# Causal attention with score products on 64 rows of the array, in half-query chunks on three pairs of banks, the full heads' diagonal zeroed by GpSimd

**Trace summary.** One profiled execution on the slowest core, in us unless ns is written; L12 is line 12 of the kernel. 1 busy time (PEld: TensorE's weight loads), 2 busy tenths in 40 slices (PEclk: granted clock), 3 DMA queues, 4 the chain that ended last, 5 costly groups with the idle time before them and its releaser, 6 DMA issues. The chain is left out here.

```text
span 1285.8 us, 23066 instructions
## 1 busy us (share of the span) xinstructions
PE 1109.6 (86%) x8286; PEld 796.1 (62%) x8339; DVE 813.6 (63%) x2778; ACT 578.4 (45%) x862; POOL 89.3 (7%) x121
## 2 busy tenths in 40 slices
PE   4797767888988766999999767999999969999997
PEld 2475644555556555999999533444444348999996
DVE  6895576648634555666555689777887256555653
ACT  2454332452444333454544312666456745445441
POOL 5240210000000100000000100000000000000000
PEclk9898878999998886999999878999999999999999
DMA  4304051212004200000000050111100000000001
GB/s 123 75 2 135 1 151 38 40 35 46 3 5 134 66 1 1 1 1 1 1 2 1 25 147 3 28 28 27 28 19 11 3 1 1 1 1 1 1 2 34
DMA packets 36648, 39.26 MB, mean 31 GB/s; under 512 B 3506, under 2 KB 25903, under 8 KB 36491
## 3 DMA queue, kind: packets, MB, share of 16 engines
q1 hardware_dynamic: 35515, 37.00, 11.6%
q0 software_dynamic: 1024, 0.79, 0.3%
HBM read 26.18 MB, written 7.73 MB: 26 GB/s over the span
## 5 line engine op out<-in xcount | busy, mean ns | idle before, releaser
L1537 DVE SCALAR_TENSOR_TENSOR r_z<-ps,r_comb,r_z 128x128 f32<-128x128 f32 x512 | 159.5, 342 | 170.0 <-issue 136.9
L1312 PEld LDWEIGHTS ps<-e_w,r_ht 128*128 128x128 f32 x2048 | 247.7, 192 | 10.9
L1312 PE MATMUL ps<-e_w,r_ht 128*128 128x128 f32 x2048 | 248.5, 275 | 0.0
L1090 DVE TENSOR_REDUCE cb_mx<-ps 128x1 f32<-128x512 f32 (+3 forms) x384 | 191.7, 551 | 39.3 <-PE ps L887 37.7
L1312 PE MATMUL ps<-r_xs,e_w 128*128 128x512 f32 x768 | 212.8, 413 | 0.0
L1395 ACT ACTIVATE r_ht<-ps 128x1024 f32<-128x1024 f32 x128 | 129.7, 1023 | 178.5 <-PE ps L1312 176.6
L887 PE MATMUL ps<-ks,qs 125*128 125x512 bf16 (+4 forms) x672 | 177.4, 315 | 3.1 <-DVE ab_mx L1090 1.2
L1312 PEld LDWEIGHTS ps<-r_xs,e_w 128*128 128x128 f32 x768 | 137.9, 193 | 23.5
L887 PE MATMUL ps<-qs,ks 128*128 128x128 bf16 (+4 forms) x809 | 144.0, 270 | 7.7 <-DMA qs<-scratch_max 4.2
L887 PEld LDWEIGHTS ps<-ks,qs 125*128 125x128 bf16 x672 | 67.5, 102 | 42.1 <-DVE cb_mx L1090 13.6
L1054 ACT ACTIVATE cb_pt<-ps 128x1024 f32<-128x1024 f32 (+2 forms) x64 | 51.8, 810 | 89.7 <-PE ps L887 89.1
(11 more groups left out here) (319 smaller groups left out, 1605.3 us busy)
## 6 DMA issues: line engine op xcount, KB each, us to landing
f_w<-in_L_ffn_w SPq DMA_DIRECT2D x16, 512.0 KB, 7.5
qs<-scratch SPq DMA_DIRECT2D x96, 64.0 KB
ks<-scratch SPq DMA_DIRECT2D x96, 64.0 KB
scratch<-ab_mixed SPq DMA_DIRECT2D x8, 384.0 KB, 3.1
scratch<-cb_mixed SPq DMA_DIRECT2D x8, 384.0 KB, 3.1
ks<-fill SPq DMA_DIRECT2D x3, 640.0 KB
qs<-fill SPq DMA_DIRECT2D x3, 616.0 KB
x<-n_L_attn_a_hidden_states SPq DMA_DIRECT2D x4, 256.0 KB, 3.5
```

Source lines behind the costliest of these rows:

```text
L1090: dve.tensor_reduce(mx[:, gi % 2, c, h, q:q + 1], ps[:, bank, 0:n], AX.X, ALU.max).then_inc(a_used, 1)
L1312: mm = lambda o, l, r, a=True, z=True: pe.matmul(o, l, r, start=a, stop=z)
L1537: dve.scalar_tensor_tensor(z[:, ti, :], ps[:, 4 + k % 2, P * i:P * i + P], comb[:, n % 2, i, e // EG, e % EG:e % EG + 1], z[:, ti, :], ALU ...
```

**Starting point.**

| what | value |
|---|---|
| time, median of 3 (lowest, highest) | 1281.89 us (1279.37, 1284.19) |
| the profiled execution: its own time, its span | 1287.82 us, 1285.8 us |
| granted clock, mean over the span | 0.942 |
| busy over the span: TensorE, its weight loads | 1109.6 us (86%), 796.1 us (62%) |
| VectorE, ScalarE, GpSimd | 813.6 us (63%), 578.4 us (45%), 89.3 us (7%) |
| first attention, 160 to 184 us (projections, stacks) | TensorE 13.89, VectorE 15.05, ScalarE 11.56 |
| first attention, 184 to 352 us (maxima and exponentials) | TensorE 144.35, VectorE 112.13, ScalarE 61.81; clock 0.93 |
| last attention, 728 to 753 us (projections, stacks) | TensorE 16.09, VectorE 17.17, ScalarE 12.76 |
| last attention, 753 to 775 us (maxima alone) | TensorE 16.74, VectorE 21.97, ScalarE 0.00 |
| last attention, 775 to 1006 us | TensorE 215.64, VectorE 187.22, ScalarE 130.48; clock 0.99 |

**Reference program.**

```python
def _masks(seq_len):
    i = jnp.arange(seq_len)[:, None]
    j = jnp.arange(seq_len)[None, :]
    diff = i - j
    global_mask = diff < 0
    local_mask = (diff < 0) | (diff > WINDOW)
    return (global_mask, local_mask)

def _attend(q, k, v, mask):
    scores = jnp.einsum('bhqd,bhkd->bhqk', q, k) * HEAD_DIM ** (-0.5)
    scores = jnp.where(mask[None, None], -jnp.inf, scores)
    w = jax.nn.softmax(scores, axis=-1)
    return jnp.einsum('bhqk,bhkd->bhqd', w, v)
...
ctx_g = _attend(q[:, :NUM_GLOBAL], k[:, :NUM_GLOBAL], v[:, :NUM_GLOBAL], gmask)
ctx_l = _attend(q[:, NUM_GLOBAL:], k[:, NUM_GLOBAL:], v[:, NUM_GLOBAL:], lmask)
```

**Change tried.** Both attention stages are rebuilt. The stacks of an even and an odd head lie on rows 0 to 63 and 64 to 127, and each product contracts over 64 rows only (61 for the maxima), one per head, into the two banks of a pair; one reduction takes the maxima of both. The banks are three pairs in one ring (`SLOTS`), used in order by all kinds of work, with two single banks for the mixed values. A group's queries go in two halves (chunks): 16 turns in place of 8 per attention. The first batch goes lower half first, the second batch upper half first. The scratch in DRAM now holds all six rows of parts per head, and the ring of stacks has six places. The front (transpose, projection, split) runs in the same ring, the split by subtracting in PSUM. Masks are added by 64-row products from tables that GpSimd makes in the first expert stage; in the exponentials' form the full heads have no mask product: GpSimd zeroes the part above the diagonal in the exponentials, ahead of their product with the values. The small transfers of a turn move from GpSimd's queue to SyncE's. The schedule is made from modelled times of VectorE and ScalarE.

```diff
-ROW_MAX = P - 3
+HALF = P // 2
+ROW_MAX = HALF - 3
...
+N_TABLES = 31
...
+def attention_tables(pool, g):
+    for n, (table, value) in enumerate(((g.neg16, 0.0), (g.eye, 0.0), (g.mask_q, 0.0), (g.mask_k, 0.0), (g.win_q, 0.0), (g.win_q0, 0.0),
+                                        (g.win_k, 0.0))):
+        pool.memset(table[:], value).then_inc(g.tables_base, 1)
+    pool.wait_ge(g.tables_base, 7)
+    rows = [(g.neg16[:, :], ALU.not_equal, -1.0, 0, [[-1, P]], 1)]
+    for d in (-1, 0, 1):
+        e = d + 1
+        rows += [(g.eye[:, e, :], ALU.not_equal, 1.0, HALF * d, [[-1, P]], 1),
+                 (g.mask_q[:, e, :], ALU.is_ge, MASKED, HALF * d, [[-1, P]], 1),
+                 (g.mask_k[:, e, :], ALU.is_ge, MASKED, -HALF * d, [[1, P]], -1)]
+        two = lambda t, lo, n: t[:, e, lo:lo + 2 * n].rearrange("p (h q) -> p h q", h=2)
+        rows += [(two(g.win_q, 0, P + WINDOW), ALU.is_ge, MASKED, WINDOW + HALF * d, [[0, 2], [-1, P + WINDOW]], 1),
+                 (two(g.win_q, 0, P + WINDOW), ALU.is_ge, MASKED, -HALF * d, [[0, 2], [1, P + WINDOW]], -1),
+                 (two(g.win_q0, 0, P), ALU.is_ge, MASKED, HALF * d, [[0, 2], [-1, P]], 1),
+                 (two(g.win_q0, 0, P), ALU.is_ge, MASKED, WINDOW - HALF * d, [[0, 2], [1, P]], -1),
+                 (two(g.win_k, 0, P), ALU.is_ge, MASKED, -HALF * d, [[0, 2], [1, P]], -1),
+                 (two(g.win_k, 0, P), ALU.is_ge, MASKED, WINDOW + HALF * d, [[0, 2], [-1, P]], 1),
+                 (two(g.win_k, 2 * P, WINDOW), ALU.is_ge, MASKED, WINDOW - P + HALF * d, [[0, 2], [-1, WINDOW]], 1)]
+    assert len(rows) == N_TABLES
+    for k, (t, op, fill, base, pattern, cm) in enumerate(rows):
+        if k:
+            pool.wait_ge(g.tables_set, k)
+        pool.affine_select(out=t, in_=t, compare_op=op, fill=fill, base=base, pattern=pattern, channel_multiplier=cm).then_inc(g.tables_set, 1)
...
+        order = [1, 2, 0, 3] if windowed else list(range(NG))
+        chunks = [(NG * b + k, b, order[k], c) for b in range(B) for c in ((0, 1) if b == 0 else (1, 0)) for k in range(NG)]
+        is_win = lambda gr: windowed and gr * GH >= NGLOBAL
+        win_keys = lambda i: (P * i - WINDOW if i else 0, P * i + P)
+        def max_units(k):
+            gi, b, gr, c = chunks[k]
+            if is_win(gr):
+                return [("win", k, i) for i in range(4 * c, 4 * c + 4)] + [("turn", k)]
+            return [("max", k, pair, q, kc) for pair in range(GH // 2) for q in range(4 * c, 4 * c + 4)
+                    for kc in range(c + 1)] + [("turn", k)]
+        def exp_steps(k):
+            gi, b, gr, c = chunks[k]
+            if is_win(gr):
+                return [("win", k, i) for i in range(4 * c, 4 * c + 4)]
+            return [("all", k, kb, pair) for kb in range(4 * c + 4) for pair in range(2)]
...
+        schedule = [(ev[0], ev) for ev in front]
+        TURN_NS, PV_LAG, LATE_NS = 7500, 3, 1500
+        units = [u for k in range(len(chunks)) for u in max_units(k)]
...
+        while units or steps or late or behind:
+            if not steps and behind:
+                nstep += 1
+                catch_up()
+                continue
+            start_max, start_exp, start_late = 1e9, 1e9, 1e9
+            if units:
+                gi, c = chunks[units[0][1]][0], chunks[units[0][1]][3]
+                start_max = t_dve
+                if gi >= RING:
+                    start_max = max(t_dve, chunk_end[gi - RING] + 4000) if gi - RING in chunk_end else 1e9
+            if steps and steps[0][1] in turned_at:
+                start_exp = max(t_act, turned_at[steps[0][1]])
+            if late:
+                start_late = max(t_dve, late[0][0])
+            if start_late <= min(start_max, start_exp) and not spread:
+                ev = late.pop(0)[1]
+                schedule.append(("a" if ev[0] != "tat" else "tat", ev))
+                t_dve = start_late + (500 if ev[0] != "tat" else 0)
+                spread = bool(units) and len(units) > 8
+            elif start_max <= start_exp:
+                u = units.pop(0)
+                schedule.append(("a", u))
+                t_dve = start_max + max_cost(u)
+                if u[0] == "turn":
+                    turned_at[u[1]] = t_dve + TURN_NS
+                spread = False
+            else:
+                st = steps.pop(0)
+                k = st[1]
+                gi, b, gr, c = chunks[k]
...
+        bank_of = lambda slot: 2 * (slot % SLOTS)
+        cols = lambda half: slice(BANK * half, BANK * half + BANK)
+        rows_of = lambda odd, k: slice(HALF * odd, HALF * odd + k)
         block = ctx.enter_context(nc.Block())
...
+            def store(hx):
+                b, half = divmod(hx, 2)
+                for r in range(3):
+                    for w, which in ((0, Q_PARTS), (1, K_PARTS)):
+                        sp.wait_ge(part[r], 2 * hx + w + 1)
+                        for c in range(NPROD):
+                            if which[c] == r:
+                                sp.dma_start(scratch[b, w, :, HD * c:HD * c + HD, cols(half)],
+                                             parts[b][:, 2 * half + w, r, :]).then_inc(stored[hx], 16)
+            def stack(gi, half):
+                b, gr = gi // NG, order[gi % NG]
                 r = gi % RING
-                if gi >= RING:
-                    sp.wait_ge(scored, last_step[gi - RING])
-                for w, dst, which in ((0, qs, Q_PARTS), (1, ks, K_PARTS)):
-                    for c, part in enumerate(which):
-                        src = scratch[b, w, part, GH * HD * gr:GH * HD * gr + GH * HD, :].rearrange("(h d) s -> d h s", d=HD)
-                        sp.dma_start(dst[HD * c:HD * c + HD, r, :, :], src).then_inc(stacked[r], 16)
-            for j in range(4):
-                store(j)
...
+                if 2 * NG < k <= 2 * NG + 2 * NG - RING:
+                    later = RING + k - 2 * NG - 1
+                    sp.wait_ge(scored, last_step[later - RING] + 1)
+                    stack(later, 0)
+                    stack(later, 1)
+                sp.wait_ge(max_step, 3 * k + 3)
+                if k:
+                    sp.wait_ge(max_stacked, 32 * k)
+                sp.dma_start(scratch_max[k].rearrange("r p q -> p r q"), np3[:, k % 2, :, :]).then_inc(max_stored, 16)
+                sp.wait_ge(max_stored, 16 * k + 16)
+                by_head = scratch_max[k].rearrange("r (h o i) q -> o r h (i q)", o=2, i=4)
+                for odd in range(2):
+                    at = HALF * odd + ROW_MAX
+                    sp.dma_start(qs[at:at + 3, gi % RING, :, cols(c)], by_head[odd]).then_inc(max_stacked, 16)
+            sp.wait_ge(max_stacked, 32 * len(chunks))
...
+                if kind == "s" and rest[0] in masks:
+                    n, st = rest
+                    off = P * st[2] - BANK * chunks[st[1]][3]
+                    own = pts[n % PTS].rearrange("p (a c) -> p a c", a=2)[:, :, off:off + P]
+                    pool.wait_ge(exped, n + 1)
+                    pool.affine_select(out=own, in_=own, compare_op=ALU.is_ge, fill=0.0, base=0, pattern=[[0, 2], [1, P]],
+                                       channel_multiplier=-1).then_inc(masked, 1)
...
+            def slot_free(slot):
+                if slot < SLOTS:
+                    return
+                kind, count = user[slot - SLOTS]
+                if kind == "xt":
+                    pe.wait_ge(norm.t_ready, count)
+                elif kind == "proj":
+                    pe.wait_ge(part[2], count)
+                elif kind == "v":
+                    pe.wait_ge(v_ready, count)
+                elif kind == "a":
+                    pe.wait_ge(a_used, count)
+                elif kind == "tat":
+                    pe.wait_ge(att_ready, count)
+                else:
+                    pe.wait_ge(exped, count)
...
+            def mask(bank, at, table, pieces):
+                for n, (half, lo, hi) in enumerate(pieces):
+                    for odd in range(2):
+                        rows = rows_of(odd, HALF)
+                        mm(ps[:, bank + odd, at + lo:at + hi], g.eye[rows, 1 + half - odd, :], table[rows, 1 + half - odd, lo:hi],
+                           n == 0, True, skip_group_check=True)
...
+            def subtract(slot, hx, r):
+                b, half = divmod(hx, 2)
+                for w in range(2):
+                    pe.wait_ge(part[r], 2 * hx + w + 1)
+                    mm(ps[:, bank_of(slot) + w, :], g.neg16[:, :], parts[b][:, 2 * half + w, r, :], False, True,
+                       skip_group_check=True).then_inc(subtracted[r], 1)
...
+                    _, k, pair, q, kc = unit
+                    stack_ready(k)
+                    r = chunks[k][0] % RING
+                    n = min(BANK, P * (q + 1) - BANK * kc)
+                    diag = kc == q // 4
                     if diag:
-                        mm(ps[:, bank, n - P:n], g.ident16[:, :], g.mask_qk[:, :], True, True)
```

(161 more changed lines are left out.)

457 lines of the change are left out of this document (197 added, 260 removed).

**Outcome.** New time over old: 1.0236, so slower.

The changed kernel took 1314.66 us (median of 4 runs, 1309.54 to 1317.66) where the kernel before took 1283.04 us on the same chip (1279.37 to 1289.7). The ratio is 1.0236, with a 95% interval of 1.018 to 1.0292: slower, where 1218 us and faster had been forecast.

What follows compares the result with a forecast made beforehand. It took TensorE as the nearer limit before and VectorE as the limit after. Savings of 39 + 8 + 28 = 75 us, less 11 given back, make 64 us less: 1218 us, range 1182 to 1265 us.

Steps and rivals of the forecast that it cites:

- two 64-row products overlap: Last attention's score products hold TensorE about 120 us; if products of an even and an odd head overlap, that halves.
- the strongest way to slower: 64-row products do not overlap, TensorE's cost stays, extra turns and in-order slots add stalls: about 1300 us; slower 0.09.
- the 72 put down: Last attention's main stretch: TensorE's busy time falls by about 72 us to 144, and VectorE becomes the limit.
- VectorE's reductions shrink by 28 us: Last attention's main stretch: 192 fewer reductions, each with some 148 ns of fixed time, save VectorE 28 us.
- 187.2 - 28 + 9 + 16: Last attention's main stretch: VectorE's 187.2 us, reductions save 28, more turns return 9, hand-overs 16; 231 shrinks to about 192.
- GpSimd's selects are hidden: Last attention: score masks go to GpSimd, 504 ns for a select of that size, 64 us in 128 pieces, hidden.
- 17 us of DMA waits: First attention: 17 us added for DMA waits within its forecast of 140 us instead of 168.
- an allowance of 11 us: Whole kernel: 11 of the 75 us saved given back for slots in fixed order and doubled scratch writes.
- 16 us of bubbles for sixteen turns: Last attention's main stretch: hand-overs of twice as many turns of the maxima cost perhaps 16 us in bubbles.
- some 39 less: Last attention's main stretch: shrinks from 231 to about 192 us, counted as 39 in the sum.
- 8 had been put down for the half-size chunks: Last attention's tail of 44 us: shrinks by about 8 us through half-size chunks.
- 204 had been forecast: First attention: 112 - 14 + 9 + 16 plus 17 of DMA waits, 140 us instead of 168, counted as 28 saved.

**Why the prediction was wrong.**

It forecast 1218 us and faster; the kernel took 1314.66 us, 2.4% slower than before. The main cause is a small transfer on which the first score of each attention hangs: it stood 27.7 us in SyncE's order of work, and with that order alone changed the kernel took 1268.51 us. Step by step:

**That two 64-row products overlap was right.** This was the doubt named as the strongest way to slower, and it did not come about. In the changed kernel's timeline two products of 512 columns, on rows 0 to 63 and 64 to 127, end together 0.39 us after the first starts, as long as one took before (0.38 to 0.40 us):

```profile
908.18 0.39 PE L984 MATMUL ps<-ks,qs 61*128 61x512 bf16 x2 [0.58 <-DVE cb_mx L1244]
908.40 0.39 PE L984 MATMUL ps<-qs,ks 64*128 64x512 bf16 x2
```

The next pair starts 0.22 us later. TensorE's work did fall, but its busy time in the last attention by 39 us, from 291.2 to 252.1, and not by the 72 put down. The masks of the maxima are four small products now for each pair of heads, 57.7 us where there were 57.5, and a part of the rest ran at the lower clock (granted 0.86 there, 0.96 before). TensorE stayed busier than VectorE (252.1 us against 217.7), so VectorE did not become the limit.

**That VectorE's reductions shrink by 28 us was mis-sized.** It counted 148 ns for each of 192 fewer. One reduction does take that much more than its columns, but the next one starts before it ends, and the group's busy time fell from 191.7 us to 174.7, by 17.0. The sum for this stretch was also not what its terms give: 187.2 - 28 + 9 + 16 is 184 us, and 192 was written; no term stands for the other 8.

**That GpSimd's selects are hidden was right**: 406 ns each, and TensorE waited for one of them once, 0.4 us. With the mask put back as products and no select at all the kernel took 1317.73 us, the same within the intervals.

**The step that failed first was the start of the attention, which the sum did not look at, and it is the main cause of the slowdown.** It took the two small transfers of each turn, which bring the maxima to the scores, as unchanged, and put 17 us of DMA waits into the first attention and none into the last. But the diff moves them from GpSimd's queue to the end of SyncE's program, behind the second batch's 24 stores and the loads of all six stacks. The first turn of the last attention was ready at 766.1 us, and its transfer was issued at 793.7. TensorE stood at the score that needs it, 26.1 us there and 30.1 in the first attention, and VectorE and ScalarE with it, since all follow one list. With only the order of SyncE's transfers changed, so that each chunk's maxima leave as soon as they are due, the kernel took 1268.51 us: about 45 us less (46 by the medians, 43 by the ratios to the kernel before, measured beside each), and 1.0% faster than the kernel before (ratio 0.99, 0.9852 to 0.9947). The added writes to the scratch, which share an allowance of 11 us in the forecast, are in that run as well, so their volume is not what cost the 45 us. The Trainium skill, "DMA: Bandwidth & Descriptors", section "Anatomy of one DMA — SWDGE (gpsimd) path", says that a wait on a semaphore happens on the issuing sequencer ahead of dispatch, not in the DMA engines. The section is on transfers issued by GpSimd; the trace agrees for SyncE's as well, where the transfer stood 27.7 us from ready to issued behind what its program has ahead of it.

**The second step that failed was to turn saved work into saved time.** The prediction let VectorE's work set the stretch, plus 16 us of bubbles for sixteen turns. Even with the transfers in the new order, without the start's stall, the last attention took 328.6 us, against 329.6 before, where about 283 had been forecast. VectorE was busy 218.0 us of it, against 243.5 before; so it had 25.5 us less to do and stood idle 110.6 us instead of 86.1, 24.5 us more. The saving went whole into idling. VectorE's maxima in the last attention, before and then with the new order (the two times are the starts of the first and the last):

```profile
L1090 DVE TENSOR_REDUCE cb_mx<-ps x384: 261/617/693, 753.0 to 1005.4; 128x1 f32<-128x512 f32 x128, 128x1 f32<-128x128 f32 x32, 128x1 f32<-128x384 f32 x32
L1251 DVE TENSOR_REDUCE cb_mx<-ps x192: 403/1082/1227, 731.5 to 1006.1; 128x2 f32<-128x1024 f32 x96, 128x2 f32<-128x256 f32 x32, 128x2 f32<-128x512 f32 x32, 128x2 f32<-128x768 f32 x32
```

From first to last they took 274.6 us instead of 252.4, 22 more where some 39 less had been forecast for this stretch. The tail behind them, up to the next stage, took 26.6 us instead of 50.0 (1006.1 to 1032.7, 1005.4 to 1055.4), 23 less where 8 had been put down for the half-size chunks. So the miss in the stretch was larger than the stage's time shows. The first attention did better, 215.5 us against 231.8, where 204 had been forecast.

**What the idle time is, as far as the runs show it.** VectorE and ScalarE now draw from three pairs of banks in one fixed order, where before VectorE had three banks and ScalarE two pairs of its own. TensorE may refill a slot only when its last user is through, and a unit of 1.2 us cannot be prepared while the other slots are held by the other engine. With two pairs instead of three, all else equal, the kernel took 1382.84 us, 114 us more than with three, and VectorE's wait for TensorE ahead of its reductions in the last attention rose from 50.5 us to 115.4. With own banks for the two engines again, and one bank fewer for the mixed values, the last attention took the same 328.9 us although it then held 12 us more of VectorE's work and 25 more of TensorE's; VectorE's wait fell only to 41.3 us. The first attention took 224.8 us then, against 215.5, and the whole kernel the same within the intervals. So the ring's depth is shown to bind, and in the last attention the ring costs about what its wider reductions save; that it accounts for all of the missing 45 us is not shown.

**The clock was not looked at, and its share is not settled.** In the kernel before, TensorE was busy 215.6 of 231 us in the main stretch and the granted clock was 0.99. With less to do, in short bursts, it was 0.89 over a like stretch of the kernel with the new order, 1.2 GHz in parts of it (a granted clock of 0.50) and 2.4 in the others. One such fall and return (stretch, its length, busy us of TensorE, its weight loads, VectorE, ScalarE and GpSimd, granted clock, DMA share, GB/s):

```profile
890.00:895.00 5.00, 3.00 (x36) 1.11 (x36) 4.68 (x5) 2.21 (x4) 0.41 (x1) 1.00 0.44 121
895.00:900.00 5.00, 4.47 (x30) 0.93 (x25) 3.05 (x3) 3.52 (x4) 0.00 (x0) 0.50 0.00 0
900.00:905.00 5.00, 4.86 (x38) 1.86 (x35) 2.36 (x6) 2.48 (x3) 0.00 (x0) 0.82 0.01 3
```

TensorE was busy 3.00 of the 5 us ahead of the fall. At the lower level two 512-column products take 0.61 us instead of 0.39, as the changed kernel's timeline shows. With each full head's product of the maxima made twice the clock was 0.99 again, and the time stayed the same within the intervals (1273.45 us against 1268.51). So a high clock bought with more work gave nothing; whether it paid for that work, or TensorE had room for it anyway, is open, and with it what the low clock costs. The Trainium skill's "TensorE: Matmul & The Clock Gate", section "A second HAM failure mode: psum-queue depth-cycling", describes a kernel that cycles through PSUM's banks, where frequent short idle times between groups of matmuls make the clock swing between its two levels; the swing above, and the drop from 0.99 to 0.89, agree with it.

**What to carry to other kernels.**

When a diff moves a small transfer on which a chain hangs from one queue to another, read what stands ahead of it in the new queue's program, with the time each issue takes, before any sum of work. Time saved on engines that pass slots to each other in one order counts only where slots are free ahead of need: compare busy and idle per stage, and ask who prepares the next unit while this one is used. And check the schedule's own assumption against the trace: it reckoned 7.5 us from a turn to the first score, the first one took 33.

**What the runs showed of the hardware.**

Issuing paced the new stores, and not their bytes: 24 of 128 KB took 15.67 us on SyncE's queue, 0.65 us each, and one landed 2.4 us after issue in the median, 3.3 at most. The stores of the kernel before, of 384 KB, took less to issue, 0.37 us in the median against 0.60, and landed after 3.1 us, 8.4 at most.

Two 512-column products on rows 0 to 63 and 64 to 127 into two banks end together in 0.39 us, and the next two start 0.22 us after them; two over 125 rows ended in 0.60 us.

GpSimd's select of 128 x 256 float32 values took 406 ns in place with two blocks of 128, against 504 ns for one of that size in the kernel before.

VectorE's reduction over two banks at once (1024 columns) took 1218 ns, and two over one bank 2 x 685 = 1370 ns if their durations are added. But reductions that follow each other overlap, so over the last attention 384 single ones held VectorE 191.7 us and 192 double ones 174.7 us.
